# Clearing the four banks of the sums by two engines at a tile's end

## The chip, the core and the metric

The kernel runs as one program on one core of a Trainium2 chip. The metric is the device time of one execution, in microseconds (us). The core has TensorE (PE; its weight loads are written PEld), VectorE (DVE), ScalarE (ACT), GpSimd (POOL), the queues that issue transfers, SBUF as working memory, and PSUM, eight banks of 512 fp32 words per partition, into which TensorE adds.

## The reference, cut to what matters

Two graph layers over 1250 nodes with 512 features and 40000 edges, sorted by their destination:

```python
h = relu(layernorm(x))
weight = einsum('rb,bio->rio', w_comp, bases)           # 32 relations out of 8 bases
msg = einsum('ni,rio->rno', h, weight)[etype, src] * edge_weight
x = x + segment_sum(msg, dst) + h_bias
h = relu(layernorm(x))
u = h @ W1.T + b1
x = x + relu(segment_sum(norm[:, None] * u[src], dst))  # edges and self loops
```

Here `norm` is the product of the inverse square roots of the degrees of an edge's two ends.

## The kernel before, in words

The kernel does not make a message for each edge. For a tile of 64 destination nodes it first sums the source rows, weighted and sorted by basis: for each of the 8 bases `b` and each of the 4 blocks `f` of 128 features it holds Z[f, b, node] in PSUM. The four feature blocks are banks 0 to 3 ("the sums"; `zbank(f)`), each [128, 8 x 64] fp32, a full bank. Bank 4 (`CB`) holds, in the same way, the counts of edges between nodes, which the second layer needs. Banks 5 to 7 serve the products (`PB`), shared small uses (`MB`) and constants (`IB`).

**The loop.** The 1250 nodes make 20 tiles, taken in pairs, in the order `TORDER`. A tile has between 5 and 73 slots (`SLOTS`), a slot being 128 edges, 335 in all. For each slot POOL gathers 128 rows by an indirect DMA (L653) into a ring of 8 buffers (`UN`); a buffer is filled again only when TensorE has used it (`s_used`, L652). DVE builds the selection matrices for batches of up to 4 slots, three batches ahead at most (`select`, L1063 to L1081). TensorE adds each slot into banks 0 to 4 by 12 matmuls (L1423) and one for the counts (L1426). These matmuls never start an accumulation afresh (`start=False`); they add to what is in the bank, so the banks have to be zero when a tile begins.

**A tile's end.** When the last slot of a tile is in, `flush` runs on two engines at once. ACT copies each of the four banks, rounded to f16, to SBUF (L764, `s_hi`). DVE takes what the rounding left, bank by bank, behind ACT (L1157, `s_lo`). Then ACT clears each bank once DVE has read it (L766, `clear`, which is L714), then waits until DVE has copied the counts out of bank 4 (L1160, `s_ci`), and clears that one too (L769). DVE masks and shifts the counts (L1162, L1163, `s_cand`), and ACT copies them to the count matrix (L772, `s_cst`). Each of the five clears raises `s_zero` by one, and TensorE's first slot of the next tile waits for all five (L1419). Thus `s_zero` stands at 5 for each tile that was ended, plus 5 from the start.

**What TensorE does meanwhile.** When a pair of tiles is complete, its Z is multiplied by the bases: 96 matmuls of 512 columns (`product`, L1440) into bank 5. A planner in the program (`place_products`) deals these out between the slots ahead of time, by fixed estimates; at most tile ends it puts about 26 of them behind the last slot, so that TensorE has work while the banks are read out and cleared. The order of every engine's work is thus written down when the kernel is built; nothing in it reacts to when things finish.

**Other work in the same queues.** Behind a flush DVE has the next batch's selection, the look-up of edge values (`values_full`, L1023, from the shared bank 6), the end of a product (`layer1`, L1207 to L1218) and the degree sums (`own`). ACT has casts of edge values (L711), the split of the bases into two f16 parts early on (L780, answered by DVE's L1193), and the normalisation of the next layer. TensorE can use bank 6 for the next purpose only when DVE has read it (`shared_free`).

Of the kernel before, what the change touches and what calls it, by code (L numbers as in the profile page):

```python
# [6 lines left out]
def gnn_kernel(nc, x, src, dst, etype, ew, bases, w_comp, h_bias, W1, b1, out):  # L7
# [10 lines left out]
    FT = D // P  # L18
# [31 lines left out]
    def tile_col(t):  # L50
        return COL[PAIR_OF[t]] + TN * (t % 2)
# [40 lines left out]
    with ctx:  # L92
# [3 lines left out]
        def sem(name):  # L96
            return ctx.enter_context(nc.semaphore(name))
# [127 lines left out]
        PS = ctx.enter_context(nc.psum_tensor("PS", [P, 8, D], f32))  # L225
# [6 lines left out]
        def zbank(f):  # L232
            return PS[:, f, :].rearrange("p (b n) -> p b n", n=TN)
# [174 lines left out]
        s_lo = sem("s_lo")  # L408
        s_zero = sem("s_zero")
# [254 lines left out]
        def _(act):  # L664
# [36 lines left out]
            for i in range(NT):  # L701
                r = XROWS[i]
# [10 lines left out]
            def clear(bank, done):  # L713
                a.copy(PS[:, bank, :], zeros[:, 0:1].to_broadcast([P, D])).then_inc(done, 1)  # L714
# [40 lines left out]
            def flush(r):  # L755
                i, q, h = TORDER[r], r // 2, TORDER[r] % 2
                n, at = TROWS[i], tile_col(i)
                if r % 2 == 0 and q >= 2:
                    act.wait_ge(s_prod, q - 1)
                if r == 2:  # L760
                    act.wait_ge(s_blo, NB)
                act.wait_ge(s_used, LAST[r] + 1)
                for f in range(FT):
                    a.activation(zt[q % 2][:, 0, f, :, TN * h:TN * (h + 1)], zbank(f), ACT.Copy, scale=ZDOWN).then_inc(s_hi, 1)  # L764
                for f in range(FT):
                    act.wait_ge(s_lo, FT * r + f + 1)  # L766
                    clear(f, s_zero)
                act.wait_ge(s_ci, r + 1)
                clear(CB, s_zero)  # L769
                act.wait_ge(s_cand, r + 1)  # L770
                for k in range(2):
                    a.copy(C[:, HA * k:HA * (k + 1), at:at + n],  # L772
                           c_i[:, k, :].rearrange("p (a d) -> p a d", d=TN)[:, :, 0:n]).then_inc(s_cst, 1)
# [39 lines left out]
            for s in range(VEND):  # L813
                for kind, k in STEPS[s]:
                    if kind == "flush":
                        flush(k)
                    elif kind == "look":
                        val_hi(k)
                    elif kind in ("sqb", "sqw"):
                        squares_of(k if kind == "sqb" else NB)  # L820
                    elif kind == "bsplit":
                        split_base(k)
                    elif kind == "wt":
                        split_w(k)
                    elif kind == "x1":
                        normalise(k)
                    elif kind == "turn":
                        turned(k)
                    elif kind == "deg":
                        act.wait_ge(s_degsum, 1)  # L830
                        a.activation(deg_p[:, :], deg[:, :], ACT.Sqrt).then_inc(s_sqrt, 1)
                    elif kind == "usplit":
                        scaled_u(k)
            turned(NT - 1)
            scaled_u(NT - 1)
            for j in range(NT):
                r = ROWS[j]
# [6 lines left out]
        def _(dve):  # L844
            v = nc.vector
# [238 lines left out]
            while sent < SRING:  # L1084
                s, k, r = BATCHES[sent]
# [6 lines left out]
            with dve.If(any_order > 0):  # L1092
# [7 lines left out]
                with dve.Fori(0, EC) as j:  # L1100
# [25 lines left out]
                    for i in range(NT):  # L1126
                        r = ROWS[i]
# [11 lines left out]
                for i in range(NT):  # L1139
                    r = ROWS[i]  # L1140
# [11 lines left out]
            def flush(r):  # L1152
                i, q, h = TORDER[r], r // 2, TORDER[r] % 2
                for f in range(FT):
                    hi, lo = (zt[q % 2][:, s, f, :, TN * h:TN * (h + 1)] for s in range(2))
                    dve.wait_ge(s_hi, FT * r + f + 1)
                    v.scalar_tensor_tensor(lo, zbank(f), ZDOWN, hi, ALU.mult, ALU.subtract).then_inc(s_lo, 1)  # L1157
                if r:
                    dve.wait_ge(s_cst, 2 * r)
                v.tensor_copy(c_i[:, 0, :], PS[:, CB, 0:HA * TN]).then_inc(s_ci, 1)  # L1160
                dve.wait_ge(s_ci, r + 1)
                v.tensor_scalar(c_i[:, 1, :], c_i[:, 0, :], int(FAC).bit_length() - 1, None, ALU.logical_shift_right)  # L1162
                v.tensor_scalar(c_i[:, 0, :], c_i[:, 0, :], int(FAC) - 1, None, ALU.bitwise_and).then_inc(s_cand, 1)  # L1163
# [87 lines left out]
            for s in range(VEND):  # L1251
# [5 lines left out]
                for kind, k in STEPS[s]:  # L1257
                    if kind == "flush":
                        flush(k)
                    elif kind == "own":  # L1260
                        own(k)
                    elif kind == "types":
                        one_hot_types(k)
                    elif kind == "look":
                        values_full(k)
                        values_low(k)
                    elif kind == "largest":
                        columns_max(1)
                    elif kind == "scale":
                        scales()  # L1270
                    elif kind == "bsplit":
                        split_base(k)
                    elif kind == "wt":
                        split_w(k)
                    elif kind == "x1":
                        layer1(k)
                    elif kind == "turn":
                        turned(k)
                    elif kind == "proj":
                        add_b(k)  # L1280
                    elif kind == "deg":
                        degrees()
                    elif kind == "usplit":
                        scaled_u(k)
# [3 lines left out]
            for j in range(NT):  # L1288
                r = ROWS[j]
# [276 lines left out]
```

## Time and profile before

| | |
|---|---|
| median of 3 runs | 789.44 us (782.11 to 793.74) |
| profiled execution | 789.62 us, of which the span of the instructions 787.6 us |
| mean granted TensorE clock | 0.848 of full speed |
| busy: PE, PEld | 566.6 us (72%), 359.8 us (46%) |
| busy: DVE, ACT, POOL | 317.5 us (40%), 204.0 us (26%), 334.6 us (42%) |
| ACT clears (L714) | 105 of them, 56.5 us busy, 617 ns each |
| DVE takes the rest (L1157) | 80 of them, 49.6 us busy |

Busy time is the time in which an engine had an instruction under way, and matmuls overlap, so a busy TensorE need not be at its peak. In a row of the timeline the first number is the start in us from the beginning of the span, the second the length of the merged instructions, then engine, line, operation, what is written and read, and the number of instructions; in brackets the idle time of the engine before it and what the profile names as the end of that idle time. The releaser is inferred from semaphore events, and where a wait has several semaphores the one that moved last is named.

### The profile page before, as it was taken

To read this page: it belongs to the slowest core of one execution; us is meant where nothing else is said; L and a number is where in the kernel's file an instruction comes from. 1 tells how busy PE (TensorE), PEld (TensorE's weight loads), DVE (VectorE), ACT (ScalarE), POOL (GpSimd) and SP (SyncE) were. 2 spreads that over 40 slices of the span, in tenths; PEclk is the share of its full clock that TensorE was granted. 3 is DMA by queue.
4 is the path that set the end of the run, shared out by engine and by line. 5 is a ranking of instruction groups with operands and counts; after the bars stand their busy time and mean duration, and the time that the engine had idled before them with its cause. 6 is when DMAs were issued, how large, how long until landed. Compare 5 with 4: busy or idle time off the path is not lost.

```text
span 787.6 us, 16645 instructions
## 1 busy us (share of the span) xinstructions
PE 566.6 (72%) x6328; PEld 359.8 (46%) x6328; DVE 317.5 (40%) x888; ACT 204.0 (26%) x377; POOL 334.6 (42%) x426
## 2 busy tenths in 40 slices
PE   2306245896886886978987967877877866579897
PEld 1205234563554454645554644544544444445443
DVE  7970486544322443434435433323442121243221
ACT  2662464423200321222303303201311000142121
POOL 2126187354555445445454453455455566500000
PEclk9556567997998998998998988998988965589999
DMA  8489755456556547457556564556556666602123
GB/s 274 160 292 397 258 147 160 128 163 178 159 152 187 164 136 201 129 155 203 153 151 171 141 195 123 151 166 194 140 166 189 187 183 193 189 13 81 41 59 75
DMA packets 43606, 130.01 MB, mean 165 GB/s; under 512 B 8911, under 2 KB 9536, under 8 KB 43462
## 3 DMA queue, kind: packets, MB, share of 16 engines
q0 software_dynamic: 27040, 99.60, 44.2%
q1 hardware_dynamic: 15004, 27.08, 10.6%
q10 hardware_dynamic: 1482, 2.18, 0.8%
q8 instruction: 61, 1.00, 0.5%
q14 instruction: 19, 0.16, 0.1%
HBM read 120.39 MB, written 11.00 MB: 167 GB/s over the span
## 4 chain that ended last, share of the span: by engine, by line
PE 55%; issue 12%; DVE 9%; another core or an unknown queue 4%; ACT 3%; DVEq 0%; ACTq 0%
PE PS L1440 21%; PE PS L1423 18%; PE PS L1511 6%; PE PS L1460 4%; PE PS L1426 3%; PE PS L1336 2%; DVE zt L1157 1%; DVE sel L1079 1%; ACT PS L714 1%; DVE room_b L1157 1%; PE PS L1449 1%; DVE x_t L1210 1%; PE PS L1344 1%; ACT room_b L764 1%
## 5 line engine op out<-in xcount | busy, mean ns | idle before, releaser
L653 POOL DMA_INDIRECT gath<-rows_layer,srcs x335 | 328.0, 979 | 335.2 <-PE PS L1426 222.7
L1423 PE MATMUL PS<-sel,gath 128*128 128x48 f16 (+7 forms) x4020 | 244.3, 215 | 95.2 <-issue 55.1
L1423 PEld LDWEIGHTS PS<-sel,gath 128*128 128x128 f16 x4020 | 212.4, 108 | 170.8 <-issue 134.9
L1440 PE MATMUL PS<-room_b,zt 128*128 128x512 f16 x480 | 139.1, 409 | 18.2 <-DVE x_t L1210 10.7
L1440 PE MATMUL PS<-room_b 128*128 128x512 f16 (+1 forms) x480 | 133.4, 402 | 22.2 <-DVE x_t L1210 13.8
L711 ACT CAST val<-val_f 128x64 f16<-128x64 f32 x42 | 11.2, 266 | 288.7 <-DVE val_f L1023 169.0
L1440 PEld LDWEIGHTS PS<-room_b 128*128 128x128 f16 (+1 forms) x480 | 48.4, 107 | 61.3 <-issue 23.7
L1426 PE MATMUL PS<-oh_ad,gath 128*128 128x30 bf16 (+7 forms) x335 | 67.3, 201 | 4.7 <-issue 4.7
L1440 PEld LDWEIGHTS PS<-room_b,zt 128*128 128x128 f16 x480 | 44.4, 103 | 56.8 <-issue 27.4
L1073 DVE TENSOR_TENSOR PS<-PS,dloc 128x24 f32<-128x24 f32 (+12 forms) x92 | 18.1, 197 | 119.4 <-PE PS L1426 78.9
L1016 DVE TENSOR_SCALAR oh_t<-PS,rel 128x256 bf16<-128x256 f32 x42 | 20.3, 483 | 94.1 <-PE PS L1336 57.6
L714 ACT COPY PS<-zeros 128x512 f32<-128x512 f32 x105 | 56.5, 617 | 1.1 <-DVE zt L1157 1.1
L1426 PEld LDWEIGHTS PS<-oh_ad,gath 128*128 128x128 bf16 x335 | 35.9, 107 | 8.1 <-issue 7.4
L764 ACT ACTIVATE room_b<-PS 128x512 f16<-128x512 f32 x40 | 20.6, 603 | 70.5 <-PE PS L1426 70.5
L1079 DVE TENSOR_TENSOR sel<-PS,val 128x192 f32<-128x192 f32 (+12 forms) x92 | 38.4, 417 | 0.0
L1511 PE MATMUL PS<-zt,room_c 128*128 128x512 f16 (+1 forms) x160 | 37.9, 392 | 0.0
L1023 DVE TENSOR_TENSOR val_f<-PS,wtT 128x64 f32<-128x64 f32 x42 | 9.3, 222 | 66.2 <-remote 39.1
L1157 DVE SCALAR_TENSOR_TENSOR zt<-PS,zt 128x512 f16<-128x512 f32 x40 | 24.8, 683 | 20.9 <-ACT zt L764 10.6
L1460 PE MATMUL PS<-w1t,hT_t 128*128 128x512 f16 (+1 forms) x120 | 29.9, 403 | 4.5 <-issue 2.5
L1157 DVE SCALAR_TENSOR_TENSOR room_b<-PS,room_b 128x512 f16<-128x512 f32 x40 | 24.8, 684 | 14.2 <-ACT room_b L764 9.4
L1075 DVE TENSOR_TENSOR oh_ad<-PS,code 128x120 bf16<-128x120 f32 (+12 forms) x92 | 29.2, 318 | 0.2 <-issue 0.2
L764 ACT ACTIVATE zt<-PS 128x512 f16<-128x512 f32 x40 | 20.6, 600 | 30.7 <-remote 15.7
(196 smaller groups left out, 427.4 us busy)
## 6 DMA issues: line engine op xcount, KB each, us to landing
room_b<-in_L_gnn_bases_dram SPq DMA_DIRECT2D x8, 1024.0 KB, 6.9
gath<-rows_layer,srcs POOLq DMA_INDIRECT x335
x_base<-in_x_dram SPq DMA_DIRECT2D x1, 2500.0 KB, 35.9
x_t<-x_base SPq DMA_DIRECT2D x19, 128.0 KB
u_t<-in_x_dram SPq DMA_DIRECT2D x9, 256.0 KB, 6.0
x_layer<-x_t SPq DMA_DIRECT2D x18, 128.0 KB
u_t<-x_layer SPq DMA_DIRECT2D x18, 128.0 KB, 2.7
out_dram<-u_t SPq DMA_DIRECT2D x18, 128.0 KB
```

The lines of the kernel that those rows point to most:

```text
L653: pool.indirect_dma_start(out=gath[:, s % UN, :], out_offset=None, in_=tab0_d[:, :], in_offset=bass.IndirectOffsetOnAxis(ap=srcs[:, s:s + ...
L714: a.copy(PS[:, bank, :], zeros[:, 0:1].to_broadcast([P, D])).then_inc(done, 1)
L764: a.activation(zt[q % 2][:, 0, f, :, TN * h:TN * (h + 1)], zbank(f), ACT.Copy, scale=ZDOWN).then_inc(s_hi, 1)
L1016: v.tensor_scalar(oh_t[:, k % 2, :, :].rearrange("p j e -> p (j e)"), PS[:, MB, 0:VB // 4 * P], rel[:, :], None, ALU.is_equal).then_inc(s_ ...
L1075: v.tensor_tensor(oh_ad[:, there, 0:k, 0:HA * w], iota_n[:, 0:HA * w].unsqueeze(1).to_broadcast([P, k, HA * w]), code[:, s:s + k].unsqueez ...
L1079: v.tensor_tensor(sel[:, there, 0:k, 0:NB * w].rearrange("p k (b d) -> p k b d", b=NB), mask.unsqueeze(2).to_broadcast([P, k, NB, w]), val ...
L1157: v.scalar_tensor_tensor(lo, zbank(f), ZDOWN, hi, ALU.mult, ALU.subtract).then_inc(s_lo, 1)
L1423: mm(there, gath[:, s % UN, D * t + P * f:D * t + P * (f + 1)], sel_parts[:, here, k, 0:NB * w, u], start=False, stop=True, skip_group_che ...
L1426: mm(there, oh_r[:, s % UN, :], oh_ad[:, here, k, 0:HA * w], start=False, stop=True, skip_group_check=True).then_inc(s_used, 1)
L1440: last = mm(PS[0:r, PB, :], zt[q % 2][:, t, f, b, 0:r], base_hl[:, b, u, f, :], start=(m == 0), stop=(m == NM - 1))
L1460: last = mm(PS[0:r, MB, :], hT_t[:, s, f, 0:r], w1t[:, t, f, :], start=(f == s == t == 0), stop=(f == FT - 1 and s == 1))
L1511: return mm(PS[0:r, FBANK[j], :], there, u_part(i, t)[0:ROWS[i], :], start=first, stop=True, skip_group_check=not first)
```

## The change

At a tile's end ACT clears only banks 0 and 1. DVE, after its four L1157, waits until all four of these are done, and clears banks 2 and 3 itself by two memsets of 128 x 512 fp32, ahead of its copy of the counts. Each clear still raises `s_zero` by one, so TensorE's wait keeps its count.

```diff
@@ flush of ScalarE
                 for f in range(FT):
                     a.activation(zt[q % 2][:, 0, f, :, TN * h:TN * (h + 1)], zbank(f), ACT.Copy, scale=ZDOWN).then_inc(s_hi, 1)
-                for f in range(FT):
+                for f in range(FT // 2):
                     act.wait_ge(s_lo, FT * r + f + 1)
                     clear(f, s_zero)
                 act.wait_ge(s_ci, r + 1)
@@ flush of VectorE
                     dve.wait_ge(s_hi, FT * r + f + 1)
                     v.scalar_tensor_tensor(lo, zbank(f), ZDOWN, hi, ALU.mult, ALU.subtract).then_inc(s_lo, 1)
+                dve.wait_ge(s_lo, FT * (r + 1))
+                for f in range(FT // 2, FT):
+                    v.memset(PS[:, f, :], 0.0).then_inc(s_zero, 1)
                 if r:
                     dve.wait_ge(s_cst, 2 * r)
                 v.tensor_copy(c_i[:, 0, :], PS[:, CB, 0:HA * TN]).then_inc(s_ci, 1)
```

## Rows read from the trace of the kernel before

**Rows 1.** The page, part 4: the chain that ended last, by engine.
```profile
PE 55%; issue 12%; DVE 9%; another core or an unknown queue 4%; ACT 3%; DVEq 0%; ACTq 0%
```

**Rows 2.** Who waited for whom: us in total, times, longest us.
```profile
POOL gath L653 <- PE PS L1426: 222.7, 137, 9.1
...
PE PS L1423 <- ACT PS L714: 15.7, 5, 8.8
```

**Rows 3.** Timeline around the fourth tile's end: start, length, engine, line.
```profile
162.10 5.78 PE L1440 MATMUL PS<-room_b,zt 128*128 128x512 f16 x26
163.48 2.06 ACT L764 ACTIVATE room_b<-PS 128x512 f16<-128x512 f32 x4 [1.95 <-PE PS L1426]
...
164.11 2.48 DVE L1157 SCALAR_TENSOR_TENSOR room_b<-PS,room_b 128x512 f16<-128x512 f32 x4 [2.31 <-issue]
...
165.40 2.68 ACT L714 COPY PS<-zeros 128x512 f32<-128x512 f32 x5
166.51 0.48 DVE L1160 CAST c_i<-PS 128x320 int32<-128x320 f32 x1
167.03 0.33 DVE L1162 TENSOR_SCALAR c_i<-c_i 128x320 int32<-128x320 int32 x1
...
168.33 0.65 PE L1423 MATMUL PS<-sel,gath 128*128 128x80 f16 x12 [0.45 <-ACT PS L714]
...
169.29 0.94 POOL L653 DMA_INDIRECT gath<-rows_layer,srcs  x1 [3.54 <-PE PS L1426]
```

**Rows 4.** Timelines of ACT and of PE around the eighteenth tile's end.
```profile
570.72 2.68 ACT L714 COPY PS<-zeros 128x512 f32<-128x512 f32 x5
...
573.64 0.71 PE L1423 MATMUL PS<-sel,gath 128*128 128x48 f16 x12 [0.38 <-DVE sel L1079]
```

**Rows 5.** Timeline around the third tile's end.
```profile
143.12 2.68 ACT L714 COPY PS<-zeros 128x512 f32<-128x512 f32 x5
...
146.27 0.68 PE L1423 MATMUL PS<-sel,gath 128*128 128x88 f16 x12
```

**Rows 6.** Groups of instructions by line: count, busy us, mean ns of one, idle before.
```profile
L714 ACT COPY PS<-zeros 128x512 f32<-128x512 f32 x105 | 56.5, 617 | 1.1 <-DVE zt L1157 1.1
...
L1079 DVE TENSOR_TENSOR sel<-PS,val 128x192 f32<-128x192 f32 x21 | 7.3, 348 | 0.0
...
L1079 DVE TENSOR_TENSOR sel<-PS,val 128x384 f32<-128x384 f32 x8 | 4.4, 548 | 0.0
```

**Rows 7.** Timeline of DVE at the start: the only large memsets of this kernel on it.
```profile
0.89 0.33 DVE L853 MEMSET hT_t<- 125x320 int32 x1 [0.89 <-PEq L1555]
1.19 0.17 DVE L854 MEMSET ones<- 128x128 f32 x1
```

**Rows 8.** Timeline around the second tile's end and up to the first product.
```profile
114.57 2.48 DVE L1157 SCALAR_TENSOR_TENSOR zt<-PS,zt 128x512 f16<-128x512 f32 x4
...
118.16 0.82 ACT L772 CAST room_c<-c_i 128x320 f16<-128x320 int32 x2
...
118.88 3.89 ACT L780 ACTIVATE room_b<-room_b,scale_i 128x2048 f16<-128x2048 f32 x2
...
135.44 1.01 PE L1440 MATMUL PS<-room_b,zt 128*128 128x512 f16 x2 [7.09 <-DVE room_b L1193]
```

**Rows 9.** Timeline around the fifteenth tile's end.
```profile
482.81 0.22 DVE L1023 TENSOR_TENSOR val_f<-PS,wtT 128x64 f32<-128x64 f32 x1
483.08 1.11 PE L1449 MATMUL PS<-ident,h_t 128*128 128x128 f32 x4 [4.40 <-DVE val_f L1023]
```

**Rows 10.** Timeline of PE: the tenth tile's end, and another long wait.
```profile
345.46 0.79 PE L1423 MATMUL PS<-sel,gath 128*128 128x72 f16 x12 [1.29 <-DVE sel L1079]
...
364.41 1.01 PE L1440 MATMUL PS<-room_b,zt 128*128 128x512 f16 x2 [2.02 <-DVE x_t L1210]
```

**Rows 11.** Stretches: length, busy us (count) of PE, PEld, DVE, ACT, POOL; clock.
```profile
345.40:353.80 8.40, 6.43 (x112) 4.92 (x112) 2.37 (x9) 0.83 (x3) 4.72 (x5) 1.00 0.47 134
...
364.20:367.50 3.30, 3.09 (x26) 2.02 (x27) 1.27 (x5) 1.11 (x2) 1.77 (x3) 0.50 0.79 209
```

## The prediction

> **What bounds the kernel now.** I read the chain of waits first: TensorE holds 55% of it, ACT 3% and DVE 9% [rows 1]. So an edit to ACT and DVE counts only where TensorE waits for them, and the question is what ends last at a tile's end. The list of waits next: TensorE waited for ACT's clear 15.7 us in 5 cases [rows 2]. That row tells too little, so I went through the timeline of all 20 tile ends.
>
> The fourth one shows the pattern. ACT's first copy starts at 163.48; DVE's four remainders end at 164.11 + 2.48 = 166.59; ACT's five clears start at 165.40, are thus about 0.52 apart, and end at 168.08; DVE's copy of the counts, 166.51 to 166.99, is done 0.47 before the fifth clear, the only one that needs it, begins at 168.08 - 0.62 = 167.46 (a clear is 617 ns). TensorE's next slot starts at 168.33, 0.25 behind the last clear [rows 3, 6]. At the eighteenth the same distance is 573.64 - 573.40 = 0.24, although the row names DVE's selection as the releaser [rows 4]: that is another semaphore that moved in the same moment, and the constant distance is the better witness. It is 0.24 to 0.25 at 12 tile ends (the 1st, 2nd, 4th, 6th, 8th to 13th, 17th and 18th). At the third it is 0.47 [rows 5], so there the products end the wait, with 0.23 to spare; two more ends have 0.51 and 0.56 to spare by the same two rows of their own, four over 1 us, and behind the last tile the final products cover everything.
>
> **The change, part by part.** At a usual end ACT's part ends sooner: two clears at 165.40 end at about 166.53. But the last two clears don't run beside the first two: DVE can start them only at 166.63, when its four remainders are written (166.59) and a wait of its own has passed, 0.04 by the step from the counts' copy (end 166.99) to the masking that waits for it (167.03) [rows 3]. Then two memsets, each s long; then the counts' copy, 0.48, which used to start at 166.51; then 0.04 to ACT; then the clear of bank 4, 0.62. So the last clear ends at 166.63 + 2s + 0.48 + 0.04 + 0.62 = 167.77 + 2s, against 168.08. The two clears that ACT no longer makes were covered by nothing but also held up nothing else; what is late next is bank 4, because its clear waits for DVE, and DVE has the memsets in front of it. **The delay is 2s - 0.31.**
>
> No row has a memset of PSUM. From below: DVE's memsets in SBUF, 0.33 us for 320 elements with the next one starting 0.30 later [rows 7]; 512 at that pace make s = 0.48. From above: the remainders work on the same banks with the same 512 elements, read two operands and take 2.48/4 = 0.62 each [rows 3]; s = 0.62. Between them lies DVE's usual slope, (548 - 348)/192 = 1.04 ns per element in the selections [rows 6], or 0.53 for 512; I take that, as it is a slope with PSUM in it. The Trainium skill, "VectorE: DVE Perf Modes", section on zero memsets, has a memset at one cycle per element whatever its type, at the page's 0.96 GHz an estimate of 0.53 for this one, and the sum below; the memset rows of this trace run quicker, and by them the sum is 1.6 us less.
>
> With s = 0.53 a usual end is 0.75 later (0.65 to 0.93 by the bounds). Eleven of the 12 pay that: 8.3 us (7.2 to 10.2). The three with little to spare pay 0.52, 0.24 and 0.19: 0.9 us (0.6 to 1.5).
>
> Behind the memsets in DVE's queue everything moves by more, 2s + 0.12 = 1.18, since the counts' copy used to start 0.08 before the last remainder had ended. Mostly DVE has pauses there, and the next selection serves slots further on. Two places have no such cover. At the **second tile's end** DVE came late (remainders from 114.57, to 117.05), ACT's copy of the counts starts at 118.16 on DVE's masking, ACT's base split follows at 118.88, and splits by ACT and DVE in turn lead up to the first product, for which TensorE waited 7.09 us [rows 8]. This chain takes the full 1.18 (1.08 to 1.36). At the **fifteenth** TensorE waited 4.40 us for a look-up that stands right behind the flush on DVE (482.81 to 483.03, TensorE from 483.08) [rows 9]: 1.18 again.
>
> Is a later TensorE caught up? Not by the gathers: at the fourth end POOL had filled its buffers and stood 3.54 us until TensorE's first slot let it go on [rows 3], and so at each of the 18 ends that a gather follows. POOL waited 222.7 us for TensorE in all [rows 2]. Every later gather moves along. The sum is 8.3 + 0.9 + 1.2 + 1.2 = **11.6 us (10.0 to 14.4)**, on the profiled execution's 789.62: **801.2**. The median of the runs, 789.44, is the same to 0.2, but the three runs lie 782 to 794.
>
> **The rivals.** *The clock falls in the longer waits (slower by more).* At the tenth end TensorE already waited 1.29 us [rows 10], and the granted clock behind it stayed at 1.00, or 2.4 GHz, for 8.4 us [rows 11]; the wait becomes 2.04, and at the seventeenth nearly as long. A wait of 2.02 at 364.41 [rows 10] lay in front of a stretch at 0.50, or 1.2 GHz [rows 11]. A stretch of 3.3 us at half speed loses at most 1.65 us of dense work; two ends with one or two such stretches each cost 3.3 to 6.6 us: 804.5 to 807.8. Against it: which waits lose the clock also depends on the idle time around them, and the other ends, by the same row of their own, stay at 1.4 us or less. It decides for slower by 2% from about three such stretches. The Trainium skill, "TensorE: Matmul & The Clock Gate", part 1, has TensorE throttled when it has been idle and released by activity; the half-speed stretch behind the 2.02 us wait agrees.
>
> *TensorE catches up (not slower).* If POOL were still filling buffers while TensorE waits, the first slots of a tile would find more rows ready, and later waits for rows would shrink by what the start lost. The place is the first 8 slots of each tile, the price up to the 9.2 us of the ends without the two chains, which leaves 2.4: 792.0 if whole. It decides where POOL has no pause at a tile's end; the 3.54 us pause speaks against it.
>
> *The memset is much cheaper (not slower).* At s = 0.155 the delay is nothing; below it a gain starts that can't pass 0.31 per end, 3.7 us over the 12, so 786 at best. That needs over three elements per ns, and the memset rows show 1.1 [rows 7]. A gain of over 2% has no mechanism at all. That the clears don't share the work as said is part of the forecast: they run one after the other.
>
> **How the numbers follow.** Forecast 0.56, clock 0.17, catching up 0.19, cheap memset 0.08. The time is the forecast's. The range 792 to 808 goes from catching up in full to the clock rival's top; outside are the cheap memset and what the spread of runs adds. Two per cent, about what a measurement of this kernel can tell from no change, is 15.8 us, or 805.2: half of the clock rival and a piece of the forecast's spread lie above, 0.15. Faster by 2% is left at 0.02, for the spread alone.
>
> **What would show it.** In the trace after: two MEMSET rows on DVE between L1157 and the counts' copy, the copy's start about 1.2 us later behind the first read-out; ACT idle about a microsecond ahead of its fifth clear, released by the counts' copy; TensorE's resume still 0.24 behind that clear, and 5.35 instead of 4.60 us behind ACT's first copy; POOL's pause at each end 0.7 longer. A last clear at 4.6 or less would refute s; the delay present but the total unchanged would refute the argument on gathers; granted clocks of 0.50 behind the tenth and seventeenth ends would be the clock rival.

## The result, and the profile after

| | before | after |
|---|---|---|
| median of 10 runs each | 788.99 us (782.11 to 793.74) | 798.23 us (793.69 to 802.41) |
| ratio | | 1.0126, 95% interval 1.0086 to 1.0166 |
| span of the profiled execution | 787.6 us | 799.7 us |
| busy: DVE, ACT | 317.5, 204.0 us | 336.5, 186.3 us |
| mean granted TensorE clock | 0.848 | 0.838 |

The kernel became 1.26% slower: 9.9 us of 789, with 6.8 to 13.1 by the interval (the ratio is of the means; the medians differ by 9.2). That is under the bound of 2%, but beyond what the runs leave uncertain. The line numbers behind the new code are higher by 3: TensorE's slot is L1426 now, the product L1443, the counts' copy L1163, the masking L1165; L1160 is the memset.

The fourth tile's end in the timeline of the kernel after (start us, length us, engine, line), to be laid beside [rows 3]:

```profile
163.39 5.78 PE L1443 MATMUL PS<-room_b,zt 128*128 128x512 f16 x26
164.74 2.06 ACT L764 ACTIVATE room_b<-PS 128x512 f16<-128x512 f32 x4 [1.91 <-PE PS L1429]
...
165.37 2.48 DVE L1157 SCALAR_TENSOR_TENSOR room_b<-PS,room_b 128x512 f16<-128x512 f32 x4 [2.27 <-issue]
...
166.66 1.13 ACT L714 COPY PS<-zeros 128x512 f32<-128x512 f32 x2
168.03 1.02 DVE L1160 MEMSET PS<- 128x512 f32 x2 [0.18 <-DVE room_b L1157]
168.97 0.47 DVE L1163 CAST c_i<-PS 128x320 int32<-128x320 f32 x1
169.47 0.59 ACT L714 COPY PS<-zeros 128x512 f32<-128x512 f32 x1 [1.68 <-DVE c_i L1163]
...
170.30 0.66 PE L1426 MATMUL PS<-sel,gath 128*128 128x80 f16 x12 [1.14 <-ACT PS L714]
...
171.28 0.95 POOL L653 DMA_INDIRECT gath<-rows_layer,srcs  x1 [4.25 <-PE PS L1429]
```

Everything is counted from ACT's first copy, 164.74 here and 163.48 before. The remainders end 3.11 us behind it in both. Before, the counts' copy began at 3.03; now it begins at 4.23, behind the two memsets. ACT has made its two clears by 3.05 and then stands idle for 1.68 us, until that copy lets it clear bank 4. The last clear ends at 5.32 instead of 4.60, TensorE's next slot starts 0.24 us behind it as before, TensorE's idle time is 1.14 instead of 0.45, and POOL's pause 4.25 instead of 3.54 us. The delay of 0.72 us is the same to a hundredth at all eleven ends, besides the second, where the clears had set the resume.

The rows of the views by group and by wait, of the kernel after:

```profile
L714 ACT COPY PS<-zeros 128x512 f32<-128x512 f32 x65 | 37.1, 607 | 35.2 <-DVE c_i L1163 34.1 <-DVE zt L1157 1.1
...
L1160 DVE MEMSET PS<- 128x512 f32 x40 | 19.4, 485 | 4.7 <-DVE room_b L1157 1.8 <-DVE zt L1157 1.8
```
```profile
POOL gath L653 <- PE PS L1429: 232.0, 131, 10.2
...
ACT PS L714 <- DVE c_i L1163: 34.1, 20, 2.2
...
PE PS L1426 <- ACT PS L714: 25.4, 11, 9.2
```

ACT lost 40 clears, from 105 [rows 6] to 65, and gained 34.1 us of waiting for the counts' copy, in all 20 ends. The work that left ACT was replaced on ACT by idle time.

The two chains that stand behind DVE. The second tile's end, up to the first product, to be laid beside [rows 8]:

```profile
113.87 2.48 DVE L1157 SCALAR_TENSOR_TENSOR zt<-PS,zt 128x512 f16<-128x512 f32 x4
...
118.56 0.82 ACT L772 CAST room_c<-c_i 128x320 f16<-128x320 int32 x2
...
135.82 1.44 PE L1443 MATMUL PS<-room_b,zt 128*128 128x512 f16 x3 [7.41 <-DVE room_b L1196]
```

From the first remainder to ACT's copy of the counts it is 4.69 us now against 3.59, and to the first product 21.95 against 20.87: 1.1 us later, through to the product 17 us further on. At the fifteenth end, beside [rows 9]:

```profile
489.11 2.48 DVE L1157 SCALAR_TENSOR_TENSOR room_b<-PS,room_b 128x512 f16<-128x512 f32 x4 [2.00 <-ACT room_b L764]
...
493.69 0.22 DVE L1023 TENSOR_TENSOR val_f<-PS,wtT 128x64 f32<-128x64 f32 x1
...
493.97 0.47 PE L1452 MATMUL PS<-ident,h_t 128*128 128x128 f32 x1 [5.51 <-DVE val_f L1023]
```

The look-up starts 4.58 us behind the first remainder; before, the remainders began at 479.41, and it was 3.40. TensorE waits 5.51 instead of 4.40.

### The profile page after: what moved, and what is told of

It is laid out like the page before. It is cut to its first block, busy times and chain, and to the rows that moved or that the text cites. A ratio compares the mean times of both kernels' runs of the same rounds, so it can differ in the third digit from the quotient of the medians.

```text
span 799.7 us, 16645 instructions
## 1 busy us (share of the span) xinstructions
PE 576.7 (72%) x6328; PEld 366.7 (46%) x6328; DVE 336.5 (42%) x928; ACT 186.3 (23%) x337; POOL 335.4 (42%) x426
## 4 chain that ended last, share of the span: by engine, by line
PE 55%; issue 11%; DVE 11%; another core or an unknown queue 3%; ACT 2%; DVEq 0%; ACTq 0%
PE PS L1443 20%; PE PS L1426 18%; PE PS L1514 6%; PE PS L1463 4%; PE PS L1429 3%; DVE room_b L1157 2%; PE PS L1339 2%; DVE zt L1157 2%; DVE PS L1160 1%; PE PS L1347 1%; DVE sel L1079 1%; PE PS L1452 1%; DVE x_t L1213 1%; ACT PS L714 1%
## 5 line engine op out<-in xcount | busy, mean ns | idle before, releaser
L653 POOL DMA_INDIRECT gath<-rows_layer,srcs x335 | 328.8, 981 | 347.7 <-PE PS L1429 232.0
L1426 PE MATMUL PS<-sel,gath 128*128 128x48 f16 (+7 forms) x4020 | 250.1, 218 | 100.5 <-issue 58.6
L1426 PEld LDWEIGHTS PS<-sel,gath 128*128 128x128 f16 x4020 | 217.8, 109 | 178.3 <-issue 144.4
L1443 PE MATMUL PS<-room_b,zt 128*128 128x512 f16 x480 | 141.0, 413 | 17.2 <-DVE x_t L1213 9.8
L1443 PE MATMUL PS<-room_b 128*128 128x512 f16 (+1 forms) x480 | 135.4, 406 | 20.7 <-DVE x_t L1213 15.6
L711 ACT CAST val<-val_f 128x64 f16<-128x64 f32 x42 | 11.1, 263 | 289.8 <-DVE val_f L1023 157.3
L1443 PEld LDWEIGHTS PS<-room_b 128*128 128x128 f16 (+1 forms) x480 | 48.4, 108 | 59.1 <-issue 22.0
L1443 PEld LDWEIGHTS PS<-room_b,zt 128*128 128x128 f16 x480 | 44.9, 104 | 57.8 <-issue 28.9
L714 ACT COPY PS<-zeros 128x512 f32<-128x512 f32 x65 | 37.1, 607 | 35.2 <-DVE c_i L1163 34.1
L1157 DVE SCALAR_TENSOR_TENSOR zt<-PS,zt 128x512 f16<-128x512 f32 x40 | 24.8, 683 | 18.6 <-ACT zt L764 10.6
L1157 DVE SCALAR_TENSOR_TENSOR room_b<-PS,room_b 128x512 f16<-128x512 f32 x40 | 24.8, 684 | 13.3 <-ACT room_b L764 9.8
L764 ACT ACTIVATE zt<-PS 128x512 f16<-128x512 f32 x40 | 20.6, 600 | 29.3 <-remote 18.8
```

The costliest lines, as they stand in the source:

```text
L653: pool.indirect_dma_start(out=gath[:, s % UN, :], out_offset=None, in_=tab0_d[:, :], in_offset=bass.IndirectOffsetOnAxis(ap=srcs[:, s:s + ...
L1426: mm(there, gath[:, s % UN, D * t + P * f:D * t + P * (f + 1)], sel_parts[:, here, k, 0:NB * w, u], start=False, stop=True, skip_group_che ...
L1443: last = mm(PS[0:r, PB, :], zt[q % 2][:, t, f, b, 0:r], base_hl[:, b, u, f, :], start=(m == 0), stop=(m == NM - 1))
```

## The experiments

The theory: TensorE's start on a tile is set by whichever of the five clears ends last, and the change makes that later because bank 4's clear waits for a copy that now stands behind two memsets on DVE. The rivals: DVE's added load as such costs the time; handing banks over has a fixed cost; longer waits are caught up by the gathers; longer waits cost clock. Each kernel was timed beside runs of the kernel before on the same chip, 12 times, the one with three banks 6 times. In the fences that follow, the columns are those of the timeline above.

**Counts first.** The memsets behind the counts' copy, all else as in the kernel after:

```diff
+                if r:
+                    dve.wait_ge(s_cst, 2 * r)
+                v.tensor_copy(c_i[:, 0, :], PS[:, CB, 0:HA * TN]).then_inc(s_ci, 1)
                 dve.wait_ge(s_lo, FT * (r + 1))
                 for f in range(FT // 2, FT):
                     v.memset(PS[:, f, :], 0.0).then_inc(s_zero, 1)
-                if r:
-                    dve.wait_ge(s_cst, 2 * r)
-                v.tensor_copy(c_i[:, 0, :], PS[:, CB, 0:HA * TN]).then_inc(s_ci, 1)
```

> VectorE copies the counts before its two memsets, as the kernel before did, and makes the memsets behind that; who clears which bank is as in the kernel after. Theory (the cost is the counts' copy held up behind the memsets, and with it the fifth clear): ScalarE's last clear ends about 4.15 us behind its first copy, the second memset about 4.5, so TensorE resumes 4.6 to 4.85 behind it, as before or a little sooner; only the two chains that stand behind VectorE at the 2nd and 15th tile's end still pay about 1 us each: 789 to 791 us, ratio 1.00. Rival (VectorE is loaded by some 1 us more at each of the 20 ends, and that is what costs): as the kernel after, 798 us, ratio 1.012.

Measured: 788.83 us, ratio 1.0009 (0.9977 to 1.0042). The fourth end in its timeline:

```profile
160.97 2.06 ACT L764 ACTIVATE room_b<-PS 128x512 f16<-128x512 f32 x4 [1.92 <-PE PS L1429]
161.60 2.48 DVE L1157 SCALAR_TENSOR_TENSOR room_b<-PS,room_b 128x512 f16<-128x512 f32 x4 [2.29 <-issue]
162.89 1.13 ACT L714 COPY PS<-zeros 128x512 f32<-128x512 f32 x2
164.00 0.48 DVE L1160 CAST c_i<-PS 128x320 int32<-128x320 f32 x1
164.51 0.59 ACT L714 COPY PS<-zeros 128x512 f32<-128x512 f32 x1 [0.49 <-DVE c_i L1160]
164.59 1.03 DVE L1163 MEMSET PS<- 128x512 f32 x2
...
165.85 0.65 PE L1426 MATMUL PS<-sel,gath 128*128 128x80 f16 x12 [0.47 <-DVE PS L1163]
```

ACT's last clear ends at 4.13 us, the second memset at 4.65, and TensorE resumes at 4.88, against 4.85 before and 5.56 after. The slowdown is gone, with the same banks on the same engines and the same load on DVE. So neither the load nor the split cost the time; the order on DVE did. The two chains behind DVE still pay: from the first remainder on, the first product at the second end comes 0.88 us later than before, the look-up at the fifteenth 1.08. Those 2 us lie within the interval of the ratio (-1.8 to 3.3 us). The memsets came out a little later than expected (4.65 for 4.5), and TensorE's resume lies just beyond the expected 4.85.

**One bank and three banks on DVE**, in the order of the kernel after (n = 1, 3):

```diff
-                for f in range(FT // 2):
+                for f in range(FT - n):
                     act.wait_ge(s_lo, FT * r + f + 1)
                     clear(f, s_zero)
...
-                for f in range(FT // 2, FT):
+                for f in range(FT - n, FT):
                     v.memset(PS[:, f, :], 0.0).then_inc(s_zero, 1)
```

> VectorE clears only bank 3, ScalarE banks 0 to 2, order as in the kernel after. Theory, from the trace after: the last clear ends one memset pace (0.54 us) sooner than with two, 4.79 instead of 5.33 us behind the first copy, against 4.60 before; 11 ends x 0.18 + 0.5 at the 2nd + 0.6 at the 15th = 3.1 us: 792 us, ratio 1.004. Rival (a fixed cost of handing banks to VectorE, a wait and a change of engine, whatever their number): near the kernel after, 798 us.

> VectorE clears banks 1 to 3, ScalarE bank 0 alone. Theory: last clear at 5.87 us behind the first copy, 1.26 later than before; 11 ends x 1.26 = 13.9, 1.6 at the 2nd, 1.7 at the 15th, 2.5 at the ends that have little to spare = 19.7 us: 808.7 us, ratio 1.025. Rival catching up (the gathers absorb a longer wait): under 800 us. Rival clock (longer waits let TensorE's clock fall): the step from two to three banks is larger than the 8 to 9 us that theory gives it, by 3 us or more, and granted clocks of 0.5 stand right behind the tile ends.

| banks on DVE | last clear behind ACT's first copy | median | ratio (95%) |
|---|---|---|---|
| 0 (before) | 4.60 us | 788.99 | 1 |
| 1 | 4.78 us | 792.04 | 1.0027 (0.9996 to 1.0059) |
| 2 (after) | 5.32 us | 798.23 | 1.0126 (1.0086 to 1.0166) |
| 3 | 5.87 us | 807.78 | 1.0261 (1.0211 to 1.0312) |

The kernels of the rows ran beside runs of the kernel before of their own, so the ratios are to be compared. They follow the last clear: about 2, 10 and 21 us for expected 3, 12 and 20. One bank costs about a tenth of three; a fixed cost of the hand-over would have shown whole with the first bank. Three banks cost all that they were expected to; the gathers caught up nothing. The step from two to three, 1.35% or 10.7 us, against 8 to 9 expected, has intervals too wide to show or exclude an extra cost of some 2 us. The sign that was named for the clock, half speed right behind the tile ends, is not in the trace with three banks: from the third end on, a granted clock of 0.50 stands within 3 us behind the resume only at the sixth.

**Clear twice.** The kernel before, with one more clear on ACT; DVE has nothing new:

```diff
                 act.wait_ge(s_ci, r + 1)
+                clear(CB, s_twice)
+                act.wait_ge(s_twice, r + 1)
                 clear(CB, s_zero)
```

> The kernel before, with ScalarE clearing bank 4 twice at each tile's end, the second behind the first; VectorE is untouched. Theory: the last clear ends 0.62 + 0.04 = 0.66 us later at each end, 5.26 us behind the first copy; 11 ends x 0.66 + 0.66 at the 2nd + 0.7 at the ends with little to spare, nothing at the 15th = 8.6 us: 797 us, ratio 1.011. Rival (VectorE's load is what costs): 789 us, ratio 1.00. Rival catching up: under 793 us.

Measured: 800.51 us, ratio 1.0107 (1.0069 to 1.0145), the last clear at 5.22 us. The fourth end:

```profile
164.37 2.06 ACT L765 ACTIVATE room_b<-PS 128x512 f16<-128x512 f32 x4 [1.99 <-PE PS L1429]
...
166.30 3.30 ACT L715 COPY PS<-zeros 128x512 f32<-128x512 f32 x6
...
169.84 0.65 PE L1426 MATMUL PS<-sel,gath 128*128 128x80 f16 x12 [1.15 <-ACT PS L715]
```

With VectorE untouched, a last clear that ends 0.62 us later costs 1.1%: 8.5 us for 8.6 expected. The time follows the clear, whoever makes it late.

**Counts at the start.** DVE stands idle while ACT makes its first copy, and the counts are ready then. Two kernels copy them there, in place of the copy behind the remainders, one with DVE clearing one bank, one with the split of the kernel after:

```diff
 (VectorE)
+                dve.wait_ge(s_used, LAST[r] + 1)
+                if r:
+                    dve.wait_ge(s_cst, 2 * r)
+                v.tensor_copy(c_i[:, 0, :], PS[:, CB, 0:HA * TN]).then_inc(s_ci, 1)
                 for f in range(FT):
...
                 v.tensor_scalar(c_i[:, 0, :], c_i[:, 0, :], int(FAC) - 1, None, ALU.bitwise_and).then_inc(s_cand, 1)
+                dve.wait_ge(s_lo, FT * (r + 1))
+                v.memset(PS[:, FT - 1, :], 0.0).then_inc(s_zero, 1)   # one bank; ScalarE clears banks 0, 1, 2 and 4
```

With two banks the memsets stand ahead of the masking, and ACT clears banks 0, 1 and 4.

> VectorE copies the counts as soon as the last slot is in, while it would wait for ScalarE's first copy anyway, makes the masks right behind the remainders, and clears bank 3; ScalarE clears banks 0 to 2 and bank 4. Theory: the fifth clear waits for nobody, ScalarE's four end at 1.92 + 3 x 0.52 + 0.6 = 4.08 us behind its first copy and VectorE's memset at about 4.05, against 4.60 before; ten ends gain up to 0.5 us before the products bound them: 5 us faster than before, 784 us, ratio 0.994. Rival (the products or VectorE's later selection set the end anyway): 789 us, ratio 1.00.

> VectorE copies the counts at once when the last slot is in, then the remainders, then clears banks 2 and 3, then masks the counts; ScalarE clears banks 0, 1 and 4. The split of the banks is that of the kernel after. Theory: the last clear is now VectorE's second memset, 3.12 + 0.18 + 0.54 + 0.49 = 4.32 us behind ScalarE's first copy against 4.60 before and 5.33 after; ten ends gain 0.28 us, the chains at the 2nd and 15th end lose some 0.6 and 0.75: 787 us, ratio 0.998, about 11 us below the kernel after with the same split. Rival (two clears on VectorE cost time wherever they stand): 798 us.

One bank: 784.31 us, ratio 0.9957 (0.9925 to 0.9989). Two banks: 792.63 us, ratio 0.9968 (0.9928 to 1.0008), on a chip where the kernel before ran 794.36. The last clears end at 4.17 and 4.32 us. So two clears on DVE are no loss in themselves; whether they are a gain the interval leaves open.

Which half of the one-bank version brings its gain, and does the masking ahead of the memset take some of it? Two kernels more: one copies the counts at the start and leaves all five clears to ACT; the other has one bank on DVE with the memset moved ahead of the masking.

```diff
 (VectorE, behind the four remainders)
+                dve.wait_ge(s_lo, FT * (r + 1))
+                v.memset(PS[:, FT - 1, :], 0.0).then_inc(s_zero, 1)   # the second kernel alone
                 dve.wait_ge(s_ci, r + 1)
                 v.tensor_scalar(c_i[:, 1, :], c_i[:, 0, :], int(FAC).bit_length() - 1, None, ALU.logical_shift_right)
```

> The kernel before, with VectorE copying the counts as soon as the last slot is in; ScalarE makes all five clears as before, VectorE none. Theory: ScalarE's own five clears end at 4.60 us behind its first copy, as before, so an earlier copy of the counts changes nothing by itself: ratio 1.00 (0.997 to 1.003). Rival (the early copy is what made the version with one bank on VectorE faster): ratio 0.995.

> Counts copied at the start, VectorE clears bank 3 at once behind the remainders and masks the counts after that; ScalarE clears banks 0 to 2 and 4. Theory: VectorE's memset ends at 3.30 + 0.49 = 3.78 us, ScalarE's clears at 4.09 end last, against 4.17 with the masks ahead and 4.60 before; at the 2nd end, where VectorE is late, 5.94 instead of 6.53: ratio 0.993 to 0.996, not to be told from the version with the masks ahead by the time alone. Rival (the products set the end, nothing to gain): 1.00.

The early copy alone: ratio 0.9988 (0.9953 to 1.0023), the last clear at 4.61 us, no difference. With one bank on DVE and the masking last: 787.18 us beside 793.39, ratio 0.9940 (0.9907 to 0.9973), the fastest of all against its own runs of the kernel before. Its fourth end:

```profile
157.58 2.06 ACT L764 ACTIVATE room_b<-PS 128x512 f16<-128x512 f32 x4 [1.99 <-PE PS L1430]
157.58 0.49 DVE L1157 CAST c_i<-PS 128x320 int32<-128x320 f32 x1 [1.72 <-PE PS L1430]
158.21 2.48 DVE L1161 SCALAR_TENSOR_TENSOR room_b<-PS,room_b 128x512 f16<-128x512 f32 x4
159.50 2.16 ACT L714 COPY PS<-zeros 128x512 f32<-128x512 f32 x4
160.87 0.48 DVE L1164 MEMSET PS<- 128x512 f32 x1 [0.18 <-DVE room_b L1161]
...
161.91 0.65 PE L1427 MATMUL PS<-sel,gath 128*128 128x80 f16 x12
```

The copy fits into the 0.63 us that DVE waits for ACT's first copy and delays no remainder here. ACT's four clears run without a gap and end at 4.08, the memset has ended at 3.77, and TensorE resumes 0.25 behind the last clear with no idle time left in front: at this end the products and the clears are done together, and a still earlier clear would bring nothing. Against the version with the masking ahead (0.9957) the intervals overlap, so the order of these two is not shown by the times.

## Why the prediction was right, and where it missed

- **What sets the end.** That the distance of 0.24 us, and not the named releaser, tells which semaphore counts, was borne out: the distance is 0.24 at 15 of the 19 ends in the kernel after. The eighteenth end's row names the selection in [rows 4]; the delay of 0.72 us appeared there too.
- **That the clears run one after the other.** ACT's two end at 166.66 + 1.13 = 167.79, and the memsets start at 168.03. Right.
- **The delay of an end**, forecast 0.75 us, measured 0.72. The terms were mis-sized and cancelled, which is luck. The first memset starts 0.18 us behind the remainders, where the prediction took 0.04 from another pair. From the first memset to the counts' copy it is 0.94 us, where 2s gave 1.06: the two memsets start 0.54 apart, as the slope of one element per cycle had it, but the copy starts before the second one's row has ended. And the copy, the step to ACT and the last clear take 1.09, where the prediction had 1.14.
- **ACT's idle time** ahead of the fifth clear: forecast "about a microsecond", measured 1.68. The prediction's own terms (166.53 to 168.21) gave 1.68; the sentence rounded badly.
- **Ends with little to spare**: 0.52 forecast at the third, 0.50 measured; 0.24 and 0.19 at the two others, 0.21 and 0.15 measured by the same rows. At the third end TensorE's resume has moved from 0.47 to 0.24 behind the clear: the clears have become the bound there.
- **The two chains**, 1.18 each: 1.1 at the second end, 1.18 at the fifteenth.
- **The sum**: by the traces 11 x 0.72 + 0.86 + 1.1 + 1.18 = 11.1 us against 11.6 forecast; the spans differ by 12.1, and the ratio of the runs gives 9.9 (6.8 to 13.1). The forecast of 801.2 us lies 3 above the median of 798.23. "Eleven pay" holds for the resumes against ACT's first copy. But an earlier clear could give back at most the time that TensorE stood idle ahead of the resume, and that is below 0.72 at four of the eleven (0.05, 0.56, 0.32 and 0.61 us at the 9th, 11th, 13th and 17th), as the products ended later there than before. So counted, the sum is about 9 us, and the runs can't tell 9 from 11. That 11.1 and 12.1 lie so near is in part chance: the profiled execution after was 1.4 us ahead when the first tile ended, and the span with three banks is only 14.2 us longer than that of the kernel before, where the ratio gives 20.6.
- **Nothing is caught up**: POOL's pause at the fourth end became 4.25 us, and the three-bank and clear-twice kernels paid in full. "0.7 longer at each end" was too even: at 16 of the 18 ends the pause grew, by 0.18 to 1.79 us, at the fourteenth it stayed, and at the seventeenth it was 0.39 shorter. In all POOL waited 232.0 us for TensorE, against 222.7 [rows 2].
- **The clock rival** did not come true where it was placed. The waits at the tenth and seventeenth end had been forecast at about 2 us; the tenth became 2.39, and the clock behind it stayed at 1.00; the seventeenth became 0.61 and not 2, as the products ended later there, and the clock stayed at 1.00 too. It did fall behind the sixth end, where the wait grew from 0.58 to 2.54 us because TensorE had finished its products 1.24 us earlier against ACT's first copy, which the change does not explain. The stretches of the kernel after (us, then busy us and count of PE, PEld, DVE, ACT, POOL, then the clock, which is the third number from the right):

```profile
353.20:361.60 8.40, 6.56 (x114) 4.82 (x114) 2.71 (x10) 0.78 (x3) 4.74 (x5) 1.00 0.51 135
...
222.40:225.80 3.40, 3.40 (x21) 1.63 (x20) 0.46 (x1) 0.00 (x0) 1.86 (x2) 0.50 0.42 105
```

and the same place of the kernel before, 1.1 us behind its resume too:

```profile
218.80:222.20 3.40, 3.40 (x34) 1.87 (x33) 0.54 (x2) 0.00 (x0) 1.73 (x2) 1.00 0.49 113
```

One such stretch costs at most 1.7 us. It is not particular to the kernel after: with the counts at the start alone (ratio 0.9988) the sixth end's wait is 2.05 us and a stretch at 0.50 begins 1.5 us behind the resume, and with one bank and the masking last (0.9940) the wait is 1.51 and the stretch begins 1.8 behind. So the length of a wait does not tell whether the clock falls: behind 2.39 us it stayed, behind 1.51 it fell, and with one bank and the masking ahead the sixth end's wait was 2.66 and the clock stayed. The mean granted clock doesn't sort the kernels: it was 0.839 with the counts first (ratio 1.0009) and 0.832 with the counts at the start alone (0.9988), against 0.838 after. Whether clock carries one or two of the 9.9 us is open.

## What to carry to other kernels

Moving work from one engine to another where both end at a common wait is worth what the last of the waited-for steps gains, so list what stands behind the moved instruction in its new queue: here a copy of 0.48 us on which the fifth clear hung. Put first in a queue whatever another engine waits for, and the work that only has to be done by the end behind it; the same two memsets cost 1.3% ahead of the copy and nothing that the runs could tell behind it (0.1%, -0.2 to 0.4). And look for idle time ahead of a chain, not only in it: the copy fitted into the 0.63 us in which DVE waited for the first read-out.

## What the runs showed of the hardware that had not been expected

A memset of PSUM started later behind its neighbour than other instructions of DVE: 0.18 us from the end of the last remainder to the memset, in every end of the kernel after, where the counts' copy, which waited for nothing there, had started 0.08 us before that end [rows 3]. Not all of this is the memset's wait for the remainders. With the counts first, the remainders had ended 0.5 us earlier, and the memset still began 0.11 us behind the end of the copy in front of it (164.48 to 164.59); so some 0.07 of the 0.18 is left for the wait. A memset of 512 fp32 words in PSUM has a row of 485 ns, but two of them follow each other every 0.54 us. The Trainium skill, "VectorE: DVE Perf Modes", section on zero memsets, has one cycle per element, an estimate of 0.53 us at its 0.96 GHz: the distance between the starts agrees with it, the row's own length does not.
